# Deformable sampling: four corners innermost and one reduction, in place of corner planes and two additions

## The edit

`gs`, the product of gathered pixels and weights, holds for each tap and channel its four corners side by side. So far it held four planes, one for each corner. The multiplications read as before and write every element four floats (16 bytes) after the last one. One TENSOR_REDUCE over the innermost four, 2304 elements in and 576 out, stands in place of an addition of 1152 and one of 576 elements. Its result lies in the first 576 elements of the same buffer, where the transposes read it. `scale` now has four counted steps for a tile in place of five.

```diff
-SPLITS, NEGS, NORMS, SCALES, OFFSET_OPS, STAT_OPS = 2, 2, 2, 5, 14, 23
+SPLITS, NEGS, NORMS, SCALES, OFFSET_OPS, STAT_OPS = 2, 2, 2, 4, 14, 23
...
-        gs = sb("gs", [P, 2, CORNERS, TAPS * C])
+        gs = sb("gs", [P, 2, TAPS * C * CORNERS])
...
                 if part == 3:
-                    step(dve.tensor_tensor(gs[:, t % 2, 0:2, :], gs[:, t % 2, 0:2, :], gs[:, t % 2, 2:4, :], ALU.add))
-                    step(dve.tensor_tensor(gs[:, t % 2, 0, :], gs[:, t % 2, 0, :], gs[:, t % 2, 1, :], ALU.add))
+                    step(dve.tensor_reduce(gs[:, t % 2, 0:TAPS * C], gs[:, t % 2, :].rearrange("p (k c) -> p k c", c=CORNERS),
+                                           AX.X, ALU.add))
                     return
...
                 g = G[:, t % 2, :].rearrange("p (k c d) -> p k c d", k=TAPS, c=CORNERS)[:, taps]
-                to = gs[:, t % 2, :, :].rearrange("p c (k d) -> p k c d", k=TAPS)[:, taps]
+                to = gs[:, t % 2, :].rearrange("p (k d c) -> p k c d", k=TAPS, c=CORNERS)[:, taps]
                 by = wt[:, n.parity, t, taps, :].unsqueeze(3).broadcast_to([P, 3, CORNERS, C])
                 step(dve.tensor_tensor(to, g, by, ALU.mult))
...
-                    last = pe.transpose(slot[:, q * P:(q + 1) * P], gs[:, t % 2, 0, 2 * q * C:2 * (q + 1) * C],
+                    last = pe.transpose(slot[:, q * P:(q + 1) * P], gs[:, t % 2, 2 * q * C:2 * (q + 1) * C],
                                         identf[:])
...
-                flat = gs[:, t % 2, :, :].rearrange("p c k -> p (c k)")
-                pe.transpose(slot[:, 0:P], flat[:, 8 * C:10 * C], identf[:]).then_inc(e_full, 1)
+                pe.transpose(slot[:, 0:P], gs[:, t % 2, 8 * C:10 * C], identf[:]).then_inc(e_full, 1)
```

## What the kernel has to compute

```python
def deform_conv3x3(x, dy, dx, w):
    ...
    y0 = jnp.floor(py)
    x0 = jnp.floor(px)
    wy = py - y0
    wx = px - x0
    ...
    sampled = gather(y0i, x0i) * ((1 - wy) * (1 - wx))[..., None] \
        + gather(y0i, x0i + 1) * ((1 - wy) * wx)[..., None] \
        + gather(y0i + 1, x0i) * (wy * (1 - wx))[..., None] \
        + gather(y0i + 1, x0i + 1) * (wy * wx)[..., None]
    return jnp.einsum('nkhwc,ock->nohw', sampled, w.reshape(O, C, K))
```

## Baseline

| | before |
|---|---|
| median of the timed runs | 4163.32 us |
| profiled execution, its own time | 4165.86 us |
| span of that profile | 4164.1 us |
| PE busy | 3539.9 us (85%) |
| DVE busy | 3401.4 us (82%) |
| ACT busy | 2277.2 us (55%) |
| POOL busy | 2545.5 us (61%) |
| chain of work that ended last | PE 31%, POOL 30%, issue 13%, DVE 12%, DMA 8%, ACT 5% |

### One profiled run, no edit

How to read it: one execution, slowest core, us unless ns; L and a number is a source line. 1 busy time by engine, 2 the same in 40 slices (tenths; PEclk the granted TensorE clock), 3 DMA queues, 4 the chain that set the end, 5 groups by cost and what they waited for, 6 DMA issues and landing times.

```text
span 4164.1 us, 58651 instructions
## 1 busy us (share of the span) xinstructions
PE 3539.9 (85%) x19880; PEld 1556.6 (37%) x19880; DVE 3401.4 (82%) x4492; ACT 2277.2 (55%) x4193; POOL 2545.5 (61%) x2564
## 2 busy tenths in 40 slices
PE   4456888999889988889899999889899988888885
PEld 1233334444334343443343444443334343443222
DVE  4468898888889888898889988888889988887612
ACT  1212555566566655566666655666666655564470
POOL 0766666667666666677666666677666666676000
PEclk9667999999999999999999999999999999998897
DMA  1344434445444444454444444454444444454204
GB/s 27 97 120 118 103 106 114 117 121 129 118 119 107 114 113 119 112 132 116 123 118 110 118 114 121 116 128 119 122 124 105 117 114 119 113 129 106 38 6 164
DMA packets 260841, 460.49 MB, mean 111 GB/s; under 512 B 123700, under 2 KB 131264, under 8 KB 260544
## 3 DMA queue, kind: packets, MB, share of 16 engines
q0 software_dynamic: 110592, 302.14, 25.8%
q1 hardware_dynamic: 134848, 121.06, 14.7%
q10 hardware_dynamic: 15104, 33.56, 2.2%
HBM read 390.85 MB, written 65.15 MB: 110 GB/s over the span
## 4 chain that ended last, share of the span: by engine, by line
PE 31%; POOL 30%; issue 13%; DVE 12%; DMA 8%; ACT 5%; SPq 0%; DVEq 0%; ACTq 0%; POOLq 0%
POOL G L540 29%; PE o L832 12%; PE ering L832 10%; PE dring L832 8%; DMA G<-table_d,idx 7%; DVE gs L660 4%; DVE mx L701 2%; DVE wt L634 1%; ACT xc L1154 1%; PE ering L900 1%; ACT xr L1154 1%; ACT xl L1154 1%; PE dring L893 1%; ACT att L1139 1%; DMA p<-x_d 1%
## 5 line engine op out<-in xcount | busy, mean ns | idle before, releaser
L540 POOL DMA_INDIRECT G<-table_d,idx x2304 | 2489.7, 1081 | 679.9 <-issue 643.8
L1213 ACT ACTIVATE p<-ering 128x512 f32<-128x512 f32 x2048 | 1135.2, 595 | 424.8 <-PE ering L832 422.9
L701 DVE TENSOR_REDUCE mx<-dring 128x1 f32<-128x1024 f32 x1024 | 1216.8, 1219 | 124.7 <-PE dring L832 110.2
L832 PE MATMUL ering<-mov,stat 98*128 98x512 bf16 x2560 | 902.3, 388 | 94.9 <-ACT p L1213 43.1
L660 DVE TENSOR_TENSOR gs<-G,wt 128x768 f32<-128x768 f32 x768 | 732.0, 953 | 276.3 <-DMA G<-table_d,idx 263.6
L832 PE MATMUL dring<-stat,mov 96*128 96x512 bf16 x2560 | 763.3, 397 | 227.0 <-DVE mx L581 98.3
L832 PEld LDWEIGHTS ering<-mov,stat 98*128 98x128 bf16 x2560 | 221.8, 97 | 968.1 <-ACT p L1213 651.1
L832 PE MATMUL o<-p,va 128*32 128x512 f32 x4096 | 545.7, 605 | 2.9 <-ACT p L1213 2.9
L1115 ACT ACTIVATE p<-ering 128x512 f32<-128x512 f32 x512 | 305.6, 597 | 440.2 <-PE ering L832 437.9
L832 PE MATMUL o<-p,v 128*128 128x512 f32 x1024 | 540.5, 614 | 1.8 <-ACT p L1115 0.7
L832 PEld LDWEIGHTS dring<-stat,mov 96*128 96x128 bf16 x2560 | 237.0, 100 | 603.9 <-issue 122.9
(11 more groups left out here) (176 smaller groups left out, 3263.7 us busy)
## 6 DMA issues: line engine op xcount, KB each, us to landing
G<-table_d,idx POOLq DMA_INDIRECT x2304
parts_d<-parts ACTq DMA_DIRECT2D x32, 768.0 KB
mov<-parts_d SPq DMA_DIRECT2D x192, 128.0 KB
stat<-parts_d SPq DMA_DIRECT2D x192, 128.0 KB
table_d<-xt SPq DMA_DIRECT2D x256, 64.0 KB
xin<-in_x SPq DMA_DIRECT2D x32, 256.0 KB, 3.5
xint<-in_xt SPq DMA_DIRECT2D x32, 256.0 KB
x_d<-x SPq DMA_DIRECT2D x32, 256.0 KB
```

The lines of the kernel that those rows point to most:

```text
L540: pool.indirect_dma_start(G[:, t % 2, CORNERS * C * k:CORNERS * C * (k + 1)], None, table_d[n.parity], bass.IndirectOffsetOnAxis(idx[:, n. ...
L701: dve.tensor_reduce(mx2[:, h, t:t + 1], slot[:], AX.X, ALU.max).then_inc(d_read, 1)
L832: return pe.matmul(to, lhsT, rhs, start=start, stop=stop)
L1213: act.activation(p2[:, w % 2, h, :], slot[:], ACT.Exp).then_inc(e_read, 1)
```

## Measured

The edit cost 6.9% of the run time.

| | before | after |
|---|---|---|
| median | 4169.01 us (8 runs) | 4454.61 us (8 runs) |
| ratio | | 1.0689, 95% interval 1.0677 to 1.0701 |
| profiled execution, its own time | 4165.86 us | 4452.43 us |
| span of that profile | 4164.1 us | 4450.6 us |
| DVE busy | 3401.4 us (82%) | 3989.9 us (90%) |

The change costs 285.6 us. The forecast was 4510 us, from 4390 to 4690.

What follows compares the result with a forecast made beforehand. VectorE was taken as the bound: 104.7 + 16.6 = 121.3 us of work an image, 125.6 with gaps, 128 with remaining waits, against 117. Over 32 images this adds 350 us, giving 4510 us, range 4390 to 4690.

Steps and rivals of the forecast that it cites:

- The reduce was forecast at 2.55 us: VectorE, per tile: one reduce over 2304 elements replaces two additions of 2.11 us and one gap; 0.41 us more per tile.
- The multiplication was forecast at 1.51 us: VectorE's three multiplications per tile, writing 16 bytes apart: 1.51 us instead of 0.95, 13.3 us for 24 in an image.
- VectorE would set the pace: Whole image: VectorE's work becomes 121.3 us, with gaps 125.6, and the image takes 128 us against 117.
- TensorE was called busy almost as long as VectorE: One image before the change: TensorE busy almost as long as VectorE's 104.7 of 117 us.
- The step that it would wait inside VectorE's pace: Image after the change: TensorE, like GpSimd, waits inside the time VectorE sets, 128 us an image.
- the waiting that fills up: VectorE's real waiting in an image: some 8 us before, some two or three microseconds staying, for gathers and TensorE.
- one image taken for all: Scaling from one image of 117 us, forecast at 128 us, to 32 images: adds 350 us.
- The ways to the other side: Strided write absorbed, with or without a faster reduce: 4110 or about 4220 us; chance of faster 0.03, same 0.02.
- the strided write is absorbed: The three multiplications' strided writes cost nothing extra: 4110 us with a faster reduce, about 4220 us without.
- The price of 4220 us: Write absorbed but reduce not faster: part of the reduce's 3.3 us per image lands, giving about 4220 us.
- the reduce from SBUF run faster than that from PSUM: Reduce reading SBUF alone beats the PSUM maximum's rate: 0.68 ns an element, 1.7 us; with write absorbed, 4110 us.
- The bound with two full element times for each write: Strided multiplications: each write costs two full element times, so a multiplication takes 1.76 us and the end is near 4690 us.

## Looking back

### Why the prediction was right, and which of its terms was off

The time was forecast at 4510 us in a range of 4390 to 4690; it is 4454.6 us, 1.0689 times the kernel before (1.0677 to 1.0701). The main cause is the strided write. Each of the 768 multiplications of 768 elements takes 1572 ns in place of 953, because neighbouring elements are written 16 bytes apart. That fills the waits of VectorE, which then sets the pace. With those writes alone, and the two additions kept, the kernel took 4367.4 us against 4159.1 before, 208 us more; with the reduce alone and dense writes it took 4157.0 us against 4159.1. (Both variants add up other numbers than the kernel, but as many of them.) The remaining 80 us or so come from the reduce too, but only on top of the strided writes.

Point by point:

- The reduce was forecast at 2.55 us, from 0.16 us fixed and 2304 elements at the 1.04 ns that additions and row maxima take. It takes 2548 ns. This step held. So did the view that it is longer than the two additions (2113 ns) although it is one instruction: it reads 2304 elements, and the additions go through 1728.
- The multiplication was forecast at 1.51 us, from a write with a stride of four floats that the kernel already made: 287 ns for 72 elements, where a dense write took 233. Measured: 1572 ns, or (1572 - 160) / 768 = 1.84 ns an element in place of 1.75. The short instruction had shown the effect and nearly its size; the miss makes 24 x 0.06 = 1.5 us of an image's work. The forecast took the shortest of four such writes; all four stand in the trace of the kernel before (ns: shortest/median/longest):

```profile
L634 DVE TENSOR_TENSOR wt<-one_less x32: 284/303/317, 109.9 to 3758.4; 128x72 f32<-128x72 f32 x32
L634 DVE TENSOR_TENSOR wt<-one_less,pos x32: 284/289/303, 110.2 to 3758.7; 128x72 f32<-128x72 f32 x32
L634 DVE TENSOR_TENSOR wt<-pos,one_less x32: 284/286/295, 110.5 to 3759.1; 128x72 f32<-128x72 f32 x32
L634 DVE TENSOR_TENSOR wt<-pos x32: 284/288/307, 110.8 to 3759.4; 128x72 f32<-128x72 f32 x32
```
- That the cause is 16 bytes was checked from both sides. With 8 bytes between neighbours the multiplication took 959 ns and the kernel 4155.5 us; with 48 bytes 1523 ns and 4423.5 us. The cost comes between 8 and 16 bytes and doesn't grow up to 48; no distance in between was run. The Trainium skill, "Advanced Engine Details and Errata", section "SBUF Cachelines", says that SBUF has lines of 16 bytes, that access is at full performance while accesses hit the same line, and that it takes at least two hits on a line to absorb the latency of the memory. 959 ns with two writes in 16 bytes and 1572 with one agree with it.
- That VectorE would set the pace held. In one image of the changed kernel it is busy 122.79 of 127.10 us; of the 4.3 us left, 1.2 are waits and the rest are pauses between 129 instructions. Load in quite another place, 2048 multiplications behind the row maxima whose results nothing uses (490 us of work and 35 us of pauses), took the kernel before from 4159.1 to 4528.3 us. So no longer step between gather and transposes is needed to lose time. But that kernel lost more than the change did, and its VectorE still waited 72 us in 2000 us, where the changed kernel's waited 24. The place of the work counts too, and why is open.
- TensorE was called busy almost as long as VectorE. By the very rows it was busy a little longer, 62.73 + 43.13 = 105.9 us of 117 against 104.7. The step that it would wait inside VectorE's pace held all the same: in the image of the changed kernel it is busy 110.97 of 127.10 us.
- The term that was mis-sized is the waiting that fills up. The forecast found some 8 us of it in an image before and kept "two or three microseconds", so that 5 to 6 us would take up load. In the image compared, waits fell from 9.2 to 1.2 us, so 8.0 us took up load. VectorE's work in turn grew by 18.5 us where 16.6 were forecast. The two misses nearly cancel, by luck: 18.5 - 8.0 = 10.5 us an image, where the forecast had 11.
- The rest is one image taken for all. From the first to the last image the starts of the `idx` instruction lie 3648.5 us apart in the kernel before and 3929.5 us in the changed one. Over 31 images that is 117.7 and 126.8 us an image. The mean rise is 9.1 us, 281 us over 31 images, where the forecast had 350 over 32. The middle 2000 us give the same picture as the single image: VectorE's waits fall from 170 to 24 us there, or from 10.0 to 1.5 us an image.
- The ways to the other side: that the strided write is absorbed (4110 us with a faster reduce, 4220 us without) didn't come true; at 16 and 48 bytes it was never absorbed. The price of 4220 us was itself too high: with dense writes and the same reduce the kernel took 4157.0 us. Nor did the reduce from SBUF run faster than that from PSUM: 2548 ns is the rate of the row maxima. The bound with two full element times for each write, 1.76 us, was too high by 0.19 us.

The same overestimate was made once more after the result. With the reduce and dense writes, 4190 to 4240 us was expected and 4157 measured, though VectorE had 104 us more to do. VectorE had 170 us of waits in 2000 us to put it into, above all the wait for gathered corners, and those fell to 122 us. With the reduce and one of three multiplications strided (273 us more work) the kernel took 46 us more. From there to the strided writes with the additions kept (461 us more work) 0.86 of each microsecond landed, and from those to the change (588 us more work) 0.61. So the price rises from nothing as the waits are used up, but these runs don't give it as a function of the waits alone; the load behind the row maxima speaks against that.

TensorE's granted clock fell with this from 0.99 to 0.96 of full speed in the middle 2000 us. It explains little of the time: all of VectorE's waits for TensorE there come to 16.8 us of 2000 (the largest, before the row maxima of L581, is 9.5), so a faster TensorE has hardly a wait of VectorE to shorten. No run holds the clock fixed.

### What to carry to other kernels

An instruction count is no price: count the elements an instruction reads and look where it writes. Before letting VectorE write f32 16 bytes apart or more, reckon with some 0.8 ns more for each element, as measured here (1.84 against 1.04); 8 bytes apart cost next to nothing. Look in the kernel's own trace for a small instruction with the same stride before moving a large one to it. Then ask how much waiting the engine has left. Here the first 104 us of work were free and beyond 273 us most of it landed, 0.6 to 0.9 of each microsecond. Take the waiting over many images and not from one, and mind that load at another place can cost more.

### What the runs showed of the hardware

- A f32 multiplication of 128 x 768 on VectorE into SBUF took 955 ns on average with writes in a row, 959 ns at 8 bytes between neighbours, 1572 ns at 16 bytes and 1523 ns at 48 bytes. That 48 bytes would be faster than 16, by 49 ns, wasn't expected, and its cause is open.
- TENSOR_REDUCE over the innermost four of 2304 f32 in SBUF took 2548 ns, which 0.16 us fixed and 1.04 ns for each element read account for. The maximum over 1024 f32 of PSUM (1219 ns) fits the same two numbers, though it writes one result where the other writes 576.
- Dense TENSOR_TENSOR reads of the buffer with corners side by side took as long as reads of the corner planes did (1354 against 1355 ns for 1152 elements): the price is paid by the write alone.
